# Two of the four low-half subtractions of the projections move from POOL to DVE in the first network

## The edit

For graph 0, both low halves (`proj_lo[:, 0, LEFT]` and `[:, 0, RIGHT]`) are made by DVE: the left one after the row maxima and ahead of the second bias, the right one after the masked attention and ahead of the third bias. POOL keeps the two of graph 1. The one semaphore of the low halves becomes one for each graph.

```diff
-        proj_hi_ready, proj_lo_ready = sem("proj_hi_ready"), sem("proj_lo_ready")
+        proj_hi_ready = sem("proj_hi_ready")
+        proj_lo_ready = [sem(f"proj_lo_ready{b}") for b in range(G)]
...
-                pe.wait_ge(proj_lo_ready, after(it, k, 2 * G, 2 * b + 2))
+                pe.wait_ge(proj_lo_ready[b], after(it, k, 2, 2))
...
         @block.gpsimd
-            def proj_low(it, k, b, m):
-                pool.wait_ge(proj_hi_ready, after(it, k, 2 * G, 2 * b + m + 1))
-                pool.tensor_tensor(proj_lo[:, b, m], proj[:, b, m], proj_hi[:, b, m].bitcast(F32),
-                                   ALU.subtract).then_inc(proj_lo_ready, 1)
+            def proj_low(it, k, m):
+                pool.wait_ge(proj_hi_ready, after(it, k, 2 * G, 2 + m + 1))
+                pool.tensor_tensor(proj_lo[:, 1, m], proj[:, 1, m], proj_hi[:, 1, m].bitcast(F32),
+                                   ALU.subtract).then_inc(proj_lo_ready[1], 1)
...
             def step(it, k, split=(), first=False):
-                proj_low(it, k, 0, LEFT)
-                proj_low(it, k, 0, RIGHT)
                 if first:
                     weights_low(3, (0,))
-                proj_low(it, k, 1, LEFT)
+                proj_low(it, k, LEFT)
                 if first:
                     weights_low(3, (1,))
-                proj_low(it, k, 1, RIGHT)
+                proj_low(it, k, RIGHT)
...
         @block.vector
+            def proj_low(it, k, m):
+                dve.wait_ge(proj_hi_ready, after(it, k, 2 * G, m + 1))
+                dve.tensor_tensor(proj_lo[:, 0, m], proj[:, 0, m], proj_hi[:, 0, m].bitcast(F32),
+                                  ALU.subtract).then_inc(proj_lo_ready[0], 1)
...
             def step(it, k):
                 proj_bias(it, k, 0)
                 score_max(it, k)
+                proj_low(it, k, LEFT)
                 proj_bias(it, k, 1)
                 attention(it, k)
+                proj_low(it, k, RIGHT)
                 proj_bias(it, k, 2)
```

## The computation

```python
h = relu(layernorm(x))
for layer in range(2):
    u = einsum('bid,bjd->bij', h, h) / sqrt(D)
    a = softmax(u, axis=-1) * adj
    attn = a / (a.sum(-1, keepdims=True) + 1e-10)
    hl, hs, hr = h @ wl.T + bl, h @ ws.T + bs, h @ wr.T + br
    ctx = (attn * upper) @ hl + diag(attn)[..., None] * hs + (attn * lower) @ hr
    h = relu(layernorm(ctx) * g + beta)
x = x + h
```

## Baseline

| | |
|---|---|
| median of three runs | 1809.91 us |
| the profiled execution's own time | 1804.54 us |
| its span in the profile | 1802.8 us |
| granted clock of PE, mean | 0.996 |
| PE busy | 1756.2 us, 97% |
| DVE busy | 1448.8 us, 80% |
| ACT busy | 1076.6 us, 60% |
| POOL busy | 770.6 us, 43% |

### One profiled run, no edit

How to read it: one execution, slowest core, us unless ns; L and a number is a source line. 1 busy time by engine, 2 the same in 40 slices (tenths; PEclk the granted TensorE clock), 3 DMA queues, 4 the chain that set the end, 5 groups by cost and what they waited for, 6 DMA issues and landing times. The chain is left out here.

```text
span 1802.8 us, 37733 instructions
## 1 busy us (share of the span) xinstructions
PE 1756.2 (97%) x11840; PEld 1713.9 (95%) x11840; DVE 1448.8 (80%) x3907; ACT 1076.6 (60%) x2222; POOL 770.6 (43%) x959
## 2 busy tenths in 40 slices
PE   7999999999999999999899999999999999999996
PEld 6999999999999999999799999999999999999996
DVE  6888888888888888888767777777877777777875
ACT  5565556566556555555656566666666665666664
POOL 4655566555666555666732222122212222221222
PEclk9999999999999999999999999999999999999998
DMA  5000111010111001110221011110011110111100
GB/s 180 26 30 29 41 38 41 15 40 29 41 38 40 15 29 41 41 38 18 77 73 42 9 41 32 41 41 28 21 32 41 41 41 9 41 32 41 41 18 18
DMA packets 55991, 68.79 MB, mean 38 GB/s; under 512 B 3616, under 2 KB 54304, under 8 KB 55968
## 3 DMA queue, kind: packets, MB, share of 16 engines
q1 hardware_dynamic: 55968, 68.51, 11.7%
HBM read 43.33 MB, written 25.17 MB: 38 GB/s over the span
## 5 line engine op out<-in xcount | busy, mean ns | idle before, releaser
L534 POOL TENSOR_TENSOR n_proj_lo<-n_proj,n_proj_hi 128x384 fp32r<-128x384 f32 x256 | 261.0, 1022 | 113.8 <-ACT n_proj_hi L451 113.1
L67 PE MATMUL n_ps_w<-n_w_hi,hT_halves 128*128 128x384 f32 x1152 | 272.2, 344 | 1.1 <-ACT n_ident_r L517 1.1
L77 PE MATMUL n_ps_w<-n_w_lo,hT_halves 128*128 128x384 f32 x1152 | 262.8, 335 | 0.0
L72 PE MATMUL n_ps_w<-n_w_hi,hT_halves 128*128 128x384 f32 x1152 | 262.7, 335 | 0.0
L451 ACT ACTIVATE n_proj_hi<-n_proj 128x384 fp32r<-128x384 f32 x256 | 133.1, 520 | 165.0 <-DVE n_proj L711 165.0
L1176 POOL TENSOR_TENSOR n_c_sigma<-n_c_var,n_half 128x2 f32<-128x2 f32 x64 | 44.6, 696 | 427.5 <-DVE n_c_var L1283 427.5
L72 PEld LDWEIGHTS n_ps_w<-n_w_hi,hT_halves 128*128 128x128 f32 x1152 | 206.3, 188 | 0.0
L77 PEld LDWEIGHTS n_ps_w<-n_w_lo,hT_halves 128*128 128x128 f32 x1152 | 206.0, 188 | 0.0
L67 PEld LDWEIGHTS n_ps_w<-n_w_hi,hT_halves 128*128 128x128 f32 x1152 | 195.2, 190 | 1.4 <-ACT n_ident_r L517 1.4
L711 DVE TENSOR_TENSOR n_proj<-n_ps_w,row 128x384 f32<-128x384 f32 x256 | 142.1, 555 | 49.4 <-PE n_ps_w L77 48.3
L1330 DVE TENSOR_TENSOR n_wh_lo<-n_ps_wh,n_wh_hi 128x512 fp32r<-128x512 f32 x192 | 132.9, 692 | 43.5 <-ACT n_wh_hi L1096 43.5
(11 more groups left out here) (147 smaller groups left out, 4904.9 us busy)
## 6 DMA issues: line engine op xcount, KB each, us to landing
x_in<-x SPq DMA_DIRECT2D x64, 384.0 KB, 3.3
x<-x_out SPq DMA_DIRECT2D x32, 384.0 KB, 2.8
out<-x_out SPq DMA_DIRECT2D x32, 384.0 KB, 2.5
adj_in<-adj SPq DMA_DIRECT2D x64, 128.0 KB, 2.7
n_w_raw<-weights SPq DMA_DIRECT2D x9, 576.0 KB, 6.7
row<-rows SPq DMA_DIRECT2D x12, 192.0 KB, 8.6
w_raw<-weights SPq DMA_DIRECT2D x3, 576.0 KB, 8.5
const<-consts SPq DMA_DIRECT2D x1, 320.0 KB, 3.5
```

The lines of the kernel that those rows point to most:

```text
L67: pe.matmul(out, a_hi, b_hi, start=(i == 0), stop=False)
L72: pe.matmul(out, a_lo, b_hi, start=False, stop=False)
L77: last = pe.matmul(out, a_hi, b_lo, start=False, stop=(i == len(pairs) - 1))
L534: pool.tensor_tensor(proj_lo[:, b, m], proj[:, b, m], proj_hi[:, b, m].bitcast(F32), ALU.subtract).then_inc(proj_lo_ready, 1)
```

## Measured

The kernel needs nearly the same time, 0.19% less.

The changed kernel takes 1805.99 us (median of 16 runs, 1804.33 to 1807.57) against 1809.78 us (16 runs, 1807.78 to 1811.71): ratio 0.9981, with a 95% interval of 0.9974 to 0.9988. It is faster by 3.8 us, 0.19% by the ratio, and the interval of 0.12 to 0.26% reaches over 0.2% on one side. The forecast was 1808.3 us.

What follows compares the result with a forecast made beforehand. The prediction took PE to set the time, with DVE's added and recovered work summing to near zero and maybe 0.1 us a turn gained, 1.6 us in all. It forecast 1808.3 us, range 1802.5 to 1812.5.

Steps and rivals of the forecast that it cites:

- the band: Whole kernel: time stays within 0.2% of before, chance 0.61; faster by over 0.2% 0.26, slower by over 0.2% 0.13.
- PE bounds the time, and pauses only in step 1, behind the landing of x: First network: PE's weight loads pause about 25 us in all, some 1.6 us in each of 16 turns.
- 128 subtractions leave POOL and cost DVE about 71 us, by the bias additions: Low halves: POOL sheds 128 subtractions of 1.02 us, 131 us; DVE takes them at 0.555 us each, about 71 us.
- Some comes back in the masking: DVE's masking: took 0.94 us with POOL working beside it, less expected with POOL idle; no size given.
- DVE's waiting ahead of the statistics shrinks first: Step 1, at the landing of x: DVE's own 0.38 us of waiting shrinks before the context is affected.
- In step 1 ACT's normalisation comes some 0.4 us later and this is absorbed: Step 1: left subtraction delays second bias and normalisation by an estimated 0.4 us; context still waits for the landing.
- Maybe 0.1 us a turn because the residual, the store and the next load of x come a shade earlier, 1.6 us in all: Turn of the loop: earlier residual, store and next load of x gain maybe 0.1 us a turn, 1.6 us in all.
- The way to slower: Steps without the landing: DVE falls behind, PE waits 0.3 us in each of 64 steps, 19 us, giving 1829 us.

## Afterwards

### Why the prediction was right about the band and short on the gain

The main cause of the 3.8 us is this. In the first network every turn of the loop, four steps, waits in its first step for x to land. That load is issued behind a store, and the store waits for DVE's second residual. The change makes the second residual end 0.26 us earlier after the first context sum of step 4 (3.78 us against 4.04), in each of 15 turns, and the way to that sum stays the same (46.20 against 46.19 us). The residual comes earlier because POOL no longer subtracts beside the masking: the masking's mean falls from 756 to 295 ns, the third bias and POOL's later work move up by 0.3 to 0.5 us, and DVE's first residual overlaps less of that work (0.69 us instead of 0.93). With POOL's residual scaling alone put earlier, and all low halves left on POOL, that residual fell to 0.54 us and the kernel took 1803.11 us, so it is this overlap that counts.

- *PE bounds the time, and pauses only in step 1, behind the landing of x.* Right in the main. With the load issued ahead of the store, the kernel before fell from 1809.8 to 1799.35 us and the changed one to 1792.25 us. One reading in it was wrong: the masked attention was put behind the landing, but both maskings run ahead of it, from 418.11 to 420.12 us where x lands at 420.99 us. Behind the landing come the last bias, aT and the scores.
- *128 subtractions leave POOL and cost DVE about 71 us, by the bias additions.* Right: 126 of them took 70.6 us up to 880 us.
- *Some comes back in the masking.* Right in kind, and no size was given. It was 58.3 us up to 880 us (mean masking 756 to 295 ns), and DVE's busy time even fell, from 1448.8 to 1446.5 us over the whole run.
- *DVE's waiting ahead of the statistics shrinks first.* Wrong in sign. DVE reached that point earlier and waited longer, 0.63 us in the turn that showed 0.38 before, and 0.87 us instead of 0.40 on average of 15 turns.
- *In step 1 ACT's normalisation comes some 0.4 us later and this is absorbed.* The second bias did start 0.47 us later (417.91 against 417.44), but the normalisation ended only 0.14 us later (420.22 against 420.08), as the step had begun 0.28 us earlier. It was absorbed: the piece from the landing to the context sum did not grow.
- *Maybe 0.1 us a turn because the residual, the store and the next load come a shade earlier, 1.6 us in all.* This is the step that failed, by its size: the mechanism was the one that acted, but the term was 0.25 us a turn, 3.7 us in 15 turns, against 3.8 us measured. The trace before had what sizes it: a masking of 0.94 us beside POOL, where an operation of the same kind and shape with one input from PSUM took 0.28 us beside POOL too. The two maskings of step 4 shrink from 0.94 and 1.09 to 0.27 and 0.28 us, which frees more of DVE than the two subtractions of 0.56 us each take ahead of the third bias, and that bias begins 0.49 us earlier. The first residual's own 0.93 us, against 0.53 us for the second, shows the same overlap with POOL.
- *The time stays within 0.2%.* It did, but barely: the gain was more than twice the 1.6 us of the forecast, 0.19%, with an interval of 0.12 to 0.26%. That the band held is in part luck.
- *The way to slower: DVE falls behind in the steps without a landing, 0.3 us in each of 64 steps.* It did not happen with both halves moved. In small it did in two neighbours: with POOL's subtractions held back until the masking was over, or the right half alone on DVE, PE paused a second time in each turn, in step 2 (31 pauses ahead of the scores instead of 16). There the last bias came 0.29 and 0.14 us later, the way to the context sum of step 4 grew by as much, and these kernels took 1808.77 and 1808.62 us, not to be told from the 1809.8 and 1809.68 us of the kernel before beside them.

The left half is enough for the gain: moved alone it gave 1804.94 us, as good as the whole change. The right half then runs on POOL after both maskings and blocks neither.

The Trainium skill, in "SBUF — State Buffer", section "Who interferes with whom", states that DVE and GpSimd share a pair of SBUF ports under an exclusive lock, that a DVE instruction with two SBUF inputs contends with a GpSimd instruction that reads SBUF, and that of two that contend the second is blocked until the first is done. The traces agree: the masking reads two SBUF tensors, and 92 of the 94 maskings of over 0.6 us in the kernel before ended 0.14 to 0.15 us after a subtraction of POOL, while the operation of the same shape with one input from PSUM took 0.28 us inside one.

### What to carry to other kernels

Take the busy time of DVE operations that run beside POOL as inflated, and look for the same operation with POOL idle before costing a move from POOL to DVE: here 70.6 us of new work left DVE's busy time 2.3 us lower than it was. Then ask which late point of a step releases a store and the load behind it, since a few tenths of a microsecond there return once a turn. A shift in time alone can move a collision onto a tiny operation and give all of it back. And when two profiles disagree with the medians, cut the turn into pieces and see which piece scatters.

### What the runs showed of the hardware

- An operation of DVE on 128x2 elements, which takes 0.17 us at its shortest, took 0.64 us beside a subtraction of POOL in the kernel with the subtractions held back, and once 1.00 us in the kernel before.
- The delay goes both ways: POOL's pair of small shifts in step 4 took 0.50 us before and 0.87 us after, when DVE's left subtraction ran beside it. It cost nothing here: the piece from the landing to the context sum of step 4 took 46.20 against 46.19 us.
- From the end of the second residual to the landing of x takes 4.2 to 5.3 us in one and the same execution of the kernel before, each time behind a 384 KB store. Where the landing was taken off the chain, the five runs of the kernel before with the early load spread over 1.1 us, against 2.4 us for the 15 runs of the kernel before beside them.
